# The mask product of the shifted attention block: fp32 factors replaced by bf16 copies

**Trace summary.** How to read it: one execution, slowest core, us unless ns; L and a number is a source line. 1 busy time by engine, 2 the same in 40 slices (tenths; PEclk the granted TensorE clock), 3 DMA queues, 4 the chain that set the end, 5 groups by cost and what they waited for, 6 DMA issues and landing times.

```text
span 7590.4 us, 148302 instructions
## 1 busy us (share of the span) xinstructions
PE 6773.2 (89%) x53940; PEld 3681.9 (49%) x53940; DVE 4810.1 (63%) x9396; ACT 3708.9 (49%) x6721; POOL 414.3 (5%) x164
## 2 busy tenths in 40 slices
PE   7988899988999889998889988889988899888997
PEld 4444454444544445544445444445444454444442
DVE  4656666666566565666666666666666666666665
ACT  3544445544445444454444554444544445544453
POOL 0000000000000000000000000000000000000000
PEclk9999999999999999999999999999999999999998
DMA  1000000000000000000000000000000000000000
GB/s 42 13 16 21 21 14 13 15 21 21 14 16 12 21 21 14 16 12 21 21 21 12 10 21 21 21 14 16 12 21 21 20 10 12 21 21 21 12 16 20
DMA packets 93361, 133.68 MB, mean 18 GB/s; under 512 B 22080, under 2 KB 75456, under 8 KB 91968
## 3 DMA queue, kind: packets, MB, share of 16 engines
q1 hardware_dynamic: 92480, 122.30, 6.5%
HBM read 19.45 MB, written 12.85 MB: 4 GB/s over the span
## 4 chain that ended last, share of the span: by engine, by line
PE 72%; DVE 14%; issue 6%; ACT 4%; SPq 1%; DMA 1%; DVEq 0%; ACTq 0%
PE lbank L605 37%; PE wbank L605 28%; PE wbank L715 5%; DVE lrs L1203 2%; DVE mx L1161 1%; SPq L572 1%; PE wbank L743 1%; DMA xsb<-lxparts 1%; ACT qs L956 1%; DVE qf L1260 1%; ACT rs L949 1%; ACT lrs L993 1%; DVE qf L1250 1%; PE wbank L635 1%; DVE xh L1135 1%
## 5 line engine op out<-in xcount | busy, mean ns | idle before, releaser
L966 ACT ACTIVATE pts<-wbank 98x452 f32<-98x452 f32 x1024 | 556.8, 544 | 937.0 <-PE wbank L715 936.6
L605 PE MATMUL wbank<-kbd,qs 128*49 128x196 f32 x8192 | 933.3, 344 | 47.3 <-DVE pr L1163 47.3
L998 ACT ACTIVATE ex<-lbank,cst 112x512 f32<-112x512 f32 x896 | 586.6, 684 | 605.9 <-PE lbank L605 602.2
L1236 DVE SCALAR_TENSOR_TENSOR kf<-ex,lbank 112x512 f32<-112x512 f32 x896 | 591.7, 684 | 416.6 <-ACT ex L998 409.5
L1260 DVE TENSOR_TENSOR qf<-qf,lbank 128x392 f32<-128x392 f32 x1024 | 534.8, 558 | 444.6 <-PE lbank L605 435.4
L1161 DVE TENSOR_REDUCE mx<-wbank 113x8 f32<-113x392 f32 x1024 | 575.1, 562 | 312.3 <-PE wbank L605 285.6
L1047 POOL TENSOR_TENSOR kbd<-ks,cst 128x1568 f32<-128x1568 f32 x128 | 361.6, 2836 | 6905.6 <-DVE ks L1144 6905.6
L605 PEld LDWEIGHTS wbank<-kbd,qs 128*49 128x49 f32 x8192 | 488.4, 125 | 455.8 <-issue 261.6
L963 ACT ACTIVATE pr<-pr 113x392 f32<-113x392 f32 x1024 | 538.8, 526 | 343.9 <-DVE pr L1163 327.3
L1005 ACT ACTIVATE ex<-lbank,cst 128x392 f32<-128x392 f32 x1024 | 552.2, 586 | 296.0 <-PE lbank L605 296.0
L605 PE MATMUL wbank<-xh,wts 128*128 128x392 f32 x1536 | 567.3, 505 | 129.6 <-DVE xh L1135 102.7
(11 more groups left out here) (158 smaller groups left out, 9415.2 us busy)
## 6 DMA issues: line engine op xcount, KB each, us to landing
qf<-lxh SPq DMA_DIRECT2D x512, 98.0 KB, 2.2
xsa<-lxparts SPq DMA_DIRECT2D x512, 49.0 KB, 1.9
xin<-x_dram SPq DMA_DIRECT2D x32, 392.0 KB, 4.2
xsb<-lxparts SPq DMA_DIRECT2D x256, 49.0 KB, 1.9
out_dram<-yo SPq DMA_DIRECT2D x32, 392.0 KB, 3.2
qf<-weights_dram SPq DMA_DIRECT2D x1, 1600.0 KB, 10.8
qf<-consts_dram SPq DMA_DIRECT2D x1, 1536.0 KB, 14.0
cst<-consts_dram SPq DMA_DIRECT2D x1, 1434.0 KB, 10.7
```

The lines of the kernel that those rows point to most:

```text
L605: return nc.tensor.matmul(dst, lhsT, rhs, start=start, stop=stop)
L966: nc.scalar.activation(pts[:, u % 2, :, :], bank[0:2 * WTOK, :].rearrange("p (k q) -> p k q", k=4)[:, :, 0:PAIRQ], ACT.Copy)\
L998: nc.scalar.activation(ex[0:TILE, s[1] % 3, :], bank[0:TILE, :], ACT.Exp, bias=C("minus1", TILE)).then_inc(e_ready, 1)
L1236: V.scalar_tensor_tensor(out=kf[:, k % 4, :], in0=ex[0:TILE, k % 3, :], scalar=1.0, in1=lbank[lplace[("zk", k)][0]][0:TILE, :], op0=ALU.mi ...
```

**Old kernel.**

- time, median of 3 runs: 7568.37 us (7564.39 to 7584.91)
- the profiled execution: its time, its span: 7592.2 us, 7590.4 us
- mean granted TensorE clock: 0.967
- PE busy: 6773.2 us, 89%
- DVE busy: 4810.1 us, 63%
- ACT busy: 3708.9 us, 49%
- chain that ended last: PE 72%, DVE 14%, issue 6%, ACT 4%
- score products, L605 wbank<-kbd,qs: x8192, 933.3 us busy
- mask products, L605 wbank<-cst, 128x196 f32: x960, 198.5 us busy

**Reference program.**

```python
# windows of 7 x 7 = 49 tokens, 4 heads of 8; 64 windows an image
attn = einsum('bwhnd,bwhmd->bwhnm', q, k) * scale
attn = attn + mask            # 0 or -100; zero for all windows but the last row and the last column of windows
attn = softmax(attn, axis=-1)
out = einsum('bwhnm,bwhmd->bwhnd', attn, v)
```

**Change tried.**

`maskq` and `maskk` are copied to bf16 tiles once in the setup, and the mask product reads these. The values 0, 1 and -100 are exact in bf16.

```diff
--- before.py
+++ after.py
@@ -379,6 +379,8 @@
         headsel = sb("headsel", [128, BLOCKS * 128], BF16)
         expsel = sb("expsel", [GATE_ROWS, EXPERTS * 128], BF16)
         identb = sb("identb", [TILE, TILE], BF16)
+        maskqb = sb("maskqb", [128, 3 * WTOK], BF16)
+        maskkb = sb("maskkb", [128, 3 * HEADS * WTOK], BF16)
 
         scratch = qf[:, :, :].rearrange("p u n -> p (u n)")
         raw_w, raw_c = W_RAW - W_KEPT, CONSTS.n - C_KEPT
@@ -703,8 +705,8 @@
                                 if cut:
 
                                     kindno = {(True, False): 0, (False, True): 1, (True, True): 2}[(low, right)]
-                                    last = mm(dst, C("maskq")[:, kindno * WTOK:(kindno + 1) * WTOK],
-                                              C("maskk")[:, kindno * HEADS * WTOK:(kindno + 1) * HEADS * WTOK],
+                                    last = mm(dst, maskqb[:, kindno * WTOK:(kindno + 1) * WTOK],
+                                              maskkb[:, kindno * HEADS * WTOK:(kindno + 1) * HEADS * WTOK],
                                               start=False)
                         last.then_inc(w_fill(("s", t, j, u)), 1)
                     if 2 <= u < UNITS + 2:
@@ -1107,6 +1109,8 @@
             V.tensor_copy(expsel[:, :].rearrange("p (a g e c) -> p a g e c", a=2, g=GROUPS, e=4),
                           expsel_raw.rearrange("p (a e g c) -> p a g e c", a=2, g=GROUPS, e=4))
             V.tensor_copy(identb[:, :], C("ident", TILE)[:, 0:TILE])
+            V.tensor_copy(maskqb[:, :], C("maskq"))
+            V.tensor_copy(maskkb[:, :], C("maskk"))
             for part in range(PARTS):
                 step(V.tensor_copy(ebias[:, part, :], W("ebias", GATE_ROWS)))
                 if part < PARTS - 1:
```

**After the run.** New time over old: 1.0144, so slower.

The kernel takes 7684.48 us after the change (median of 4 runs, 7660.56 to 7708.30) and 7575.42 us before (7564.39 to 7584.91): ratio 1.0144, 95% interval 1.0108 to 1.0181. It became slower by 109 us; faster by 50 us had been forecast. The ratios leave out runs over 1.5% above the fastest of the same kernel, which concerns one experiment only (bf16 in the first half of the masks): four of its ten runs, of 7684 to 7743 us.

The account below looks back on a forecast made before the run. It took TensorE to bound block 1's score steps: masks save 2.1 us an image, 66 us in the run, three quarters kept leaves 50 us, setup casts cost about 1 us; forecast 7518 us, 7478 to 7560 in 8 cases of 10.

Parts of the forecast that it names:

- TensorE bounds the score steps: In block 1's score steps, TensorE was claimed to set the pace, one product starting as the last leaves off, without idle time.
- The chain's 72% for TensorE: In block 1, the chain of waits was said to be followed through TensorE for 72%.
- A single mask saves 0.16 to 0.25 us: In the seven score steps an image with one mask product, bf16 was to cut its 0.34 us by 0.16 to 0.25.
- A step with four masks saves 0.2 to 0.4 us: In two score steps an image, masks already run beside score products, so only 0.2 to 0.4 us of 0.71 was claimed.
- Three quarters are kept, 50 us: Over the run, waits for VectorE or ScalarE were to hide part of the 66 us saved, leaving 50 us.
- Nothing else changes: Not stated in the prediction; besides mask savings and hidden gain, it counted only two setup casts, about 1 us once.
- Slower if the change of type stalls the array: At 480 masks amid fp32 products, type changes might cost 0.1 us net each: 7616 us; slower had chance 0.04.

**Why the prediction was wrong.**

The main cause of the measured 109 us is TensorE's clock: with shorter mask products TensorE stands idle for longer in steps that VectorE paces, the chip grants it the lower of its two clocks more often (mean 0.967 before, 0.952 after; some 500 and 735 us at 1.2 GHz), and all products in those stretches take up to twice as long. In the two profiled executions, whose spans differ by 68 us, some 66 us are such stretches: 9 of 30 images for 5 have some 28 us at half clock behind the gates product and last 11 us longer for it, and 11 others have a further 3.4 us and last 2 us longer. With bf16 masks in the loop and its start left where it was, the kernel was no faster (7690 us) and the clock lower (0.940). With TensorE's wait for the gates filled by 12 useless products an image, giving the masks' busy time back with further useless bf16 products took the time from 7491 to 7454 us and the clock from 0.974 to 0.988. Beside it stands a second cause that has nothing to do with the mask: 30 fewer instructions ahead of the loop lengthen the wait for instructions after each branch back from 3.9 to 6.2 us an image. That alone, with the loop untouched, made the kernel 84 us slower (7653 us, 7570 for the kernel before beside it). The wait is the larger part (two profiled executions, both with a mean clock of 0.967, differ by 47 us) and the clock the rest: over all runs the mean clocks were 0.961 to 0.967 for 0.966 to 0.976, which at the price below is an estimated 37 us. The two losses, 84 and 121 us one by one, don't add up to the 109 us of both.

Point by point:

- *TensorE bounds the score steps.* Only in part. The stretch that the forecast read, in the first half of an image, shows no idle time of TensorE's products over two steps, but all but 0.02 us of the first mask's gain is gone before the second step starts: it does so 3.47 us after the first (1017.94 to 1021.41) where it was 3.49 (1031.53 to 1035.02). A weight load between them waits for VectorE to write `qf`, in every image 0.20 to 0.21 us before the change and 0.45 to 0.46 after it. Before, and after:

```profile
1034.56 0.10 PEld L605 LDWEIGHTS lbank<-xsa,wsa 128*128 128x128 bf16 x1 [0.21 <-DVE qf L1250]
...
1020.97 0.10 PEld L607 LDWEIGHTS lbank<-xsa,wsa 128*128 128x128 bf16 x1 [0.45 <-DVE qf L1254]
```

The second mask's 0.25 us is kept. The wait for `lxparts` takes the third mask's gain whole (0.54 us became 0.78), and in the second half the steps wait 0.94 and 0.56 us for the subtraction into `pr` already before the change. The chain's 72% for TensorE hid that.
- *A single mask saves 0.16 to 0.25 us.* Right, at the upper end: 0.25 us (1.14 to 0.89).
- *A step with four masks saves 0.2 to 0.4 us.* Too small: 0.54 us at full clock (1.51 to 0.97).
- *Three quarters are kept, 50 us.* Too much, and not what decided the outcome. The products save 7 x 0.25 + 2 x 0.54 = 2.8 us an image. Followed through an image with the same clock pattern in both kernels (231.9 us from gates to gates each), VectorE's start times gain about 0.25 us in each of three places where the masks shorten the path ahead of the gates, and 0.5 us in the step behind them: 1.25 us an image, 44% of it, 37 us in the run.
- *Nothing else changes.* The forecast doesn't say this, but its sum ends with the gain that is kept: it has no term for TensorE's clock and none for where the loop starts. This is the step that failed. The wait at the start of the loop grew by 68 us in all and takes the 1.25 us back in the same image, so it ends where it did. And the clock is not given: what a product no longer does, TensorE stands idle where VectorE paces, and it spent some 234 us more at 1.2 GHz (501 and 735 us), which cost more than 37 us.
- *The price of a stretch at half clock* can be read from the kernel before: an image with 34.1 us at half clock takes 242.4 us on average, one with 10.2 us takes 232.1, so 0.43 us for each. With the wait for the gates filled, bf16 masks have some 210 us more at half clock than fp32 ones. An estimate at this price is 90 us, less 37 us of gain: 53 us, and 45 us were measured (7491 and 7447 us). It is rough: the price is that of the stretch behind the gates, most of the 210 us lie ahead of them, and the wait at the loop's start also differs, 110.8 and 96.1 us.
- *Slower if the change of type stalls the array.* The kernel was slower, but not for this reason. With four times as many bf16 products the kernel was not slower than with fp32 masks by more than 8 us (7454 and 7447 us).

The Trainium skill, page "TensorE: Matmul & The Clock Gate", section "Part 1: The HAM clock gate (the "warmup" mystery)", says that "the default state is throttled, and activity releases the throttle". The runs agree in what drives the clock: 12 useless products an image raise it from about 0.97 to 0.988. They don't agree that activity always releases it: after the change TensorE was busy for 10.00 of 10.00 us in the middle of a stretch that stayed at half clock for over 30 us.

What stays open: why the clock stays down for some 28 us behind the gates in one image of the kernel before and for 3 in the next, at the same waits. With the first half's masks alone in bf16 (no filling) the runs scattered from 7566 to 7743 us, so how the loss is shared between the halves of the image without the filling isn't settled. The busy time was given back in the filled kernel alone; that it acts the same way without the filling, where even the unchanged kernel scatters with its clock, is argued and not shown. How far the wait at the loop's start and the clock add up in the full change isn't either: without that wait the clock was lower still (0.940) and the time no better (7690 us).

**What to carry to other kernels.**

Before you shorten a product, look at what ends the next wait: in a stretch that VectorE paces, the time saved becomes idle time of TensorE, and the clock may fall for it and cost more than was saved. Read the granted clock by windows, not as a mean, and try filling the longest wait with useless products of constant tiles: here 12 of them in an image took the kernel before from 7569 us to 7447. In a kernel with a loop, compare the wait ahead of the first instruction of the body as well, since any change in the number of instructions ahead of it can move that wait by microseconds each time round.

**What the runs showed of the hardware.**

- The kernel before, unchanged, took between 7534 and 7632 us, with mean granted clocks of 0.976 to 0.961 in step with the times: its scatter goes with the clock's. The filled kernel's four runs lie within 6.2 us (7445.19 to 7451.40).
- Useless work, 12 products an image in TensorE's wait for the gates, made the kernel before faster by 1.6% (ratio 0.9837, 0.9789 to 0.9885).
- The start of a loop body leaves TensorE idle for 3 to 4.8 us an image at one place in the instruction stream and 5.5 to 7.6 at another; in the worse one a single weight load runs, and the next instruction starts 2.7 us behind it (4439.68 and 4442.38).
